# Adapter rows of the next group: B rows of two units gathered ahead, A rows through two buffers

**Trace summary.** How to read it: one execution, slowest core, us unless ns; L and a number is a source line. 1 busy time by engine, 2 the same in 40 slices (tenths; PEclk the granted TensorE clock), 3 DMA queues, 4 the chain that set the end, 5 groups by cost and what they waited for, 6 DMA issues and landing times. The chain is left out here.

```text
span 1259.6 us, 15414 instructions
## 1 busy us (share of the span) xinstructions
PE 1184.5 (94%) x5664; PEld 991.3 (79%) x5664; DVE 930.1 (74%) x1475; ACT 503.4 (40%) x873; POOL 217.6 (17%) x221
## 2 busy tenths in 40 slices
PE   0889999999989999999999999999999999999997
PEld 0678888887778878887888778878887888888786
DVE  8776765764889999738777885677778838777875
ACT  1322222243544445535333452533335525343343
POOL 5044237100000035411000232200003500000000
PEclk9889999999999999999999999999999999999999
DMA  8667877763267678523333684133348631333563
GB/s 290 206 197 239 252 244 235 265 225 129 92 226 250 211 266 319 178 75 88 101 92 115 225 299 163 34 101 92 101 136 283 218 124 52 97 88 107 192 233 126
DMA packets 120110, 219.41 MB, mean 174 GB/s; under 512 B 11234, under 2 KB 61538, under 8 KB 114275
## 3 DMA queue, kind: packets, MB, share of 16 engines
q1 hardware_dynamic: 114658, 210.02, 51.3%
q0 software_dynamic: 5376, 8.40, 2.0%
HBM read 172.08 MB, written 46.30 MB: 173 GB/s over the span
## 5 line engine op out<-in xcount | busy, mean ns | idle before, releaser
L717 POOL DMA_INDIRECT low_raw<-in_lora_a,ia_u x96 | 102.6, 1069 | 556.3 <-DVE at_r L1027 311.2
L1546 PE MATMUL bank_a<-z_r,w_r 128*128 128x512 f32 x672 | 161.9, 390 | 4.6 <-ACT s L969 4.6
L1546 PE MATMUL bank_d<-z_r,w_r 128*128 128x512 f32 x672 | 161.5, 389 | 3.0 <-DVE u L1468 3.0
L1546 PE MATMUL bank_c<-z_r,w_r 128*128 128x512 f32 x672 | 161.8, 390 | 1.0 <-DVE u L1449 1.0
L1546 PEld LDWEIGHTS bank_a<-z_r,w_r 128*128 128x128 f32 x672 | 125.6, 188 | 31.9 <-issue 6.2
L1546 PEld LDWEIGHTS bank_d<-z_r,w_r 128*128 128x128 f32 x672 | 126.1, 188 | 29.6 <-issue 3.4
L1546 PEld LDWEIGHTS bank_c<-z_r,w_r 128*128 128x128 f32 x672 | 125.9, 188 | 28.4 <-issue 2.2
L1027 DVE TENSOR_TENSOR w_r<-w_r 128x512 fp32r<-128x512 f32 x196 | 131.1, 686 | 0.9 <-ACT w_r L760 0.9
L760 ACT ACTIVATE act_r<-act 128x512 fp32r<-128x512 f32 x140 | 86.7, 628 | 75.6 <-PE bank_a L1546 29.8
L1027 DVE TENSOR_TENSOR act_r<-act,act_r 128x512 fp32r<-128x512 f32 x140 | 96.1, 689 | 26.0 <-ACT act_r L760 24.8
L760 ACT ACTIVATE w_r<-w_r 128x512 fp32r<-128x512 f32 x196 | 110.9, 620 | 4.5 <-DMA w_r<-gate_up_scratch 4.5
(11 more groups left out here) (247 smaller groups left out, 1935.6 us busy)
## 6 DMA issues: line engine op xcount, KB each, us to landing
w_r<-gate_up_scratch SPq DMA_DIRECT2D x84, 512.0 KB, 3.7
wdn<-down_split_scratch SPq DMA_DIRECT2D x28, 1024.0 KB, 5.7
wdn<-down_split_scratch SPq DMA_DIRECT2D x28, 768.0 KB, 5.4
toep<-kernel_scratch SPq DMA_DIRECT2D x32, 512.0 KB, 4.3
xa<-in_x_t SPq DMA_DIRECT2D x8, 1024.0 KB, 9.5
x_scratch<-x1t SPq DMA_DIRECT2D x8, 1024.0 KB, 6.5
res<-x_scratch SPq DMA_DIRECT2D x8, 1024.0 KB, 5.6
out_x<-res SPq DMA_DIRECT2D x8, 1024.0 KB, 5.0
```

Source lines behind the costliest of these rows:

```text
L717: pool.indirect_dma_start(dst, None, t["lora_a"], bass.IndirectOffsetOnAxis(ap=ia_u[:, sample:sample + 1], axis=0)).then_inc(a_in if g els ...
L1546: last = pe.matmul(out, wk[a], xk[b], start=start and n == 0, stop=stop and n == total - 1, skip_group_check=more)
```

**Timings so far.**

| what | value |
|---|---|
| time, median of 3 runs | 1263.0 us (1262.01 to 1264.06) |
| the profiled execution: its time, its span | 1261.47 us, 1259.6 us |
| TensorE matmuls busy | 1184.5 us (94% of the span) |
| VectorE, ScalarE, GpSimd busy | 930.1, 503.4, 217.6 us |
| granted TensorE clock, mean | 0.989 of full speed |
| GpSimd L717, A row gathers | 96, 1069 ns each; 556.3 us idle before them, 311.2 of it for the split of A rows |
| splits: ScalarE high part of `act_r`, VectorE low part | 628 ns, 689 ns each |
| software DMA queue (the gathers) | 8.40 MB, 2.0% of the DMA engines' span |
| down phases that prepare a next group, by TensorE | 462.8 to 534.0, 702.2 to 774.4, 942.6 to 1015.4 us |
| VectorE in the first of them | no idle time shown from 463.2 to 478.4 us |

**Task.**

```python
def _L1_cond_ref(x, adapter_ids, base_weight, base_bias, lora_A_w, lora_B_w):
    result = jnp.einsum('bsd,od->bso', x, base_weight) + base_bias
    A = lora_A_w[adapter_ids]          # one adapter per sample, rank 16
    Bw = lora_B_w[adapter_ids]
    h = jnp.einsum('bsd,brd->bsr', x, A)
    return result + jnp.einsum('bsr,bor->bso', h, Bw)

def _L1_ffn_ref(x, gate_w, gate_su, gate_sv, up_w, up_su, up_sv, down_w, down_su, down_sv):
    a = linear(x, gate_w * (gate_su @ gate_sv))
    b = linear(x, up_w * (up_su @ up_sv))
    return linear(jax.nn.silu(a) * b, down_w * (down_su @ down_sv))

x = x + ffn0(cond0(x))
x = x + _L1_ffn_ref(_L1_cond_ref(x, ...), ...)
```

**Change tried.** In `down`, the B rows of the next group's units 0 and 1 are split at steps 0 and 1 instead of 7 and 29. The A rows are split at steps 13, 21, 29 and 37 instead of 3, 15, 28 and 42, and alternate between the buffers `low_raw0` and `low_raw1`, each with its own semaphore. GpSimd gathers the B rows of units 0 and 1 first, then the A rows of all four units, then the B rows of units 2 and 3. The first output evacuations (C11) move one step later.

```diff
--- before.py
+++ after.py
@@ -70,13 +70,13 @@
 NGU = 2 * PAIRS
 
 XT_STEPS = (8, 9, 10, 11, 26, 30, 31, 33)
-AT_STEPS = (3, 15, 28, 42)
-BG_STEPS = (7, 29)
+AT_STEPS = (13, 21, 29, 37)
+BG_STEPS = (0, 1)
 
 T4_STEP = 12
 R21_STEPS, R12_STEPS = (22, 24), (23, 25)
 R22_STEPS, C22_STEPS = (32, 34), (35, 36)
-C11_STEPS, C21_STEPS = (37, 38), (43, 44)
+C11_STEPS, C21_STEPS = (38, 39), (43, 44)
 
 AT_SLOTS = (25, 26, 28, 30)
 
@@ -299,7 +299,7 @@
         out_out = [sem(f"out{n}_stored") for n in range(2)]
         idx_step = sem("row_index_step")
         idx_ready = sem("row_indices")
-        a_in = sem("adapter_a_in")
+        a_in = [sem(f"adapter_a{n}_in") for n in range(2)]
         a_first_in = [sem(f"first_adapter_a_in{n}") for n in range(UNITS)]
         b_in = [sem(f"adapter_b_in{n}") for n in range(2)]
         at_hi = sem("adapter_a_high")
@@ -399,7 +399,7 @@
 
         def b_home(g, u):
 
-            return (0, 1, 0, 1)[u] if g == 0 else (1, 1, 1, 0)[u]
+            return u % 2
 
         def b_count(g, u):
 
@@ -709,14 +709,14 @@
                 pool.tensor_tensor(c[3], block(n, 1, 2), c[1], ALU.subtract).then_inc(s_comb, 1)
 
             def gather_a(g, u):
-                if g:
-                    wait(pool, at_split, 4 * g + u)
+                if g and u >= 2:
+                    pool.wait_ge(at_split, UNITS * g + u - 1)
                 for s in range(8):
                     sample = GS * g + 8 * u + s
-                    dst = a_first[:, u, s] if g == 0 else low_raw[0][:, s * KD * RANK1:(s + 1) * KD * RANK1]
+                    dst = a_first[:, u, s] if g == 0 else low_raw[u % 2][:, s * KD * RANK1:(s + 1) * KD * RANK1]
                     pool.indirect_dma_start(dst, None, t["lora_a"],
                                             bass.IndirectOffsetOnAxis(ap=ia_u[:, sample:sample + 1], axis=0)
-                                            ).then_inc(a_in if g else a_first_in[u], 16)
+                                            ).then_inc(a_in[u % 2] if g else a_first_in[u], 16)
 
             def gather_b(g, u):
                 n = UNITS * g + u
@@ -742,17 +742,16 @@
                 pool.wait_ge(bg_split, UNITS * g)
                 if g == 1:
                     pool.wait_ge(dw_split, 3 * PAIRS)
+                gather_b(g, 0)
+                gather_b(g, 1)
+                pool.wait_ge(bg_split, UNITS * g + 1)
                 gather_a(g, 0)
-                gather_b(g, 0)
-                gather_a(g, 1)
-                pool.wait_ge(bg_split, UNITS * g + 1)
-                gather_b(g, 1)
-                gather_a(g, 2)
                 pool.wait_ge(bg_split, UNITS * g + 2)
-                gather_b(g, 2)
-                gather_a(g, 3)
-                pool.wait_ge(at_split, UNITS * g + 4)
-                gather_b(g, 3)
+                for u in range(1, UNITS):
+                    gather_a(g, u)
+                for u in (2, 3):
+                    pool.wait_ge(at_split, UNITS * g + u + 1)
+                    gather_b(g, u)
 
         @block_.scalar
         def _(act):
@@ -814,8 +813,8 @@
 
             def at_high(g, u):
                 if g:
-                    act.wait_ge(a_in, 128 * (UNITS * (g - 1) + u + 1))
-                    src = low_raw[0][:].rearrange("p (s k r) -> p k s r", k=KD, r=RANK1)
+                    act.wait_ge(a_in[u % 2], 128 * (2 * (g - 1) + u // 2 + 1))
+                    src = low_raw[u % 2][:].rearrange("p (s k r) -> p k s r", k=KD, r=RANK1)
                 else:
                     act.wait_ge(a_first_in[u], 128)
                     src = a_first[:, u].rearrange("p s (k r) -> p k s r", k=KD)
@@ -876,6 +875,8 @@
             def bg_high(g, u):
                 act.wait_ge(b_in[b_home(g, u)], 16 * b_count(g, u))
                 wait(act, z_full, 8 * g + (4 if u >= 2 else 0))
+                if (g, u) == (1, 0):
+                    act.wait_ge(dw_out, 80 * PAIRS)
                 high(bg_r[:, u % 2, 0], low_raw[b_home(g, u)][:]).then_inc(bg_hi, 1)
 
             def hm_high(g, u):
@@ -1251,7 +1252,7 @@
 
             def at_low(g, u):
                 dve.wait_ge(at_hi, UNITS * g + u + 1)
-                src = (low_raw[0][:].rearrange("p (s k r) -> p k s r", k=KD, r=RANK1) if g else
+                src = (low_raw[u % 2][:].rearrange("p (s k r) -> p k s r", k=KD, r=RANK1) if g else
                        a_first[:, u].rearrange("p s (k r) -> p k s r", k=KD))
                 low(at_r[g % 2][:, u, 1].rearrange("p k (s r) -> p k s r", r=RANK1), src,
                     at_r[g % 2][:, u, 0].rearrange("p k (s r) -> p k s r", r=RANK1)).then_inc(at_split, 1)
```

**Outcome.** About level: a run takes 0.33% less time than it did.

| | before | after |
|---|---|---|
| time, median of 10 runs each | 1263.22 us (1260.7 to 1266.59) | 1259.09 us (1256.84 to 1263.11) |
| ratio, 95% interval | | 0.9967 (0.9953 to 0.998) |
| the profiled execution: its time, its span | 1261.47 us, 1259.6 us | 1257.53 us, 1255.7 us |
| mean granted clock of that execution | 0.989 | 0.986 |
| VectorE, ScalarE, GpSimd busy | 930.1, 503.4, 217.6 us | 932.3, 505.4, 214.7 us |

What follows compares the result with a forecast made beforehand. The prediction took TensorE, busy 94% of the span, to set the time: 1263.0 less 4.3 us of idle plus 0.6 for early B splits, about 1259.5 us, 8 times in 10 between 1257.5 and 1262.5.

Steps and rivals of the forecast that it cites:

- lead: A copies in down: slack after issue of 5.2, 6.0, 6.8 and 7.7 us against a 5.7 us landing.
- The schedule of the gathers: GpSimd's A gathers in down: first unit starts near 470.5 us, the others follow at once into the other buffer.
- The half microsecond of stand that was allowed for: ScalarE at the A copies in down: at most half a microsecond of stand, which the hidden slots absorb.
- The rival, that the loads of down weights would lengthen the landings: Last three A units per group stand ScalarE 2.3 us, pass on 1 each: 1267.7 us; slower by over 0.2%: 0.06.
- The 4.3 us to be removed: TensorE's waits for hidden values in two banks, three down phases, 2.5 and 1.8 us: all expected to go.
- the hidden slots absorb most of a stand: Down phases: three hidden slots take up most of ScalarE's stand at A copies; the rest is TensorE's 4.3 us.
- The price of the two early B splits: VectorE at steps 0 and 1 of down: 2 x 0.6 us, mostly within its spare; 0.2 us TensorE idle a group.

**Why the prediction held, and which of its terms did not.**

The main cause of the measured 4.1 us: ScalarE no longer stands in front of A rows that have not landed. In the kernel before it stood 12.4 us in six such copies, at steps 15 and 42 of each down phase that prepares a group, and the hidden copies queued behind them reached TensorE late. The line of the kernel before, among ScalarE's waits:

```profile
ACT at_r L760 <- DMA low_raw<-in_lora_a,ia_u: 12.4, 6, 2.6
```

Over steps 7 to 48 (of 0 to 48 in `down`) of the three phases TensorE now needs 171.56 us instead of 177.62. With the A gathers of units 1 to 3 left out of the kernel before, and nothing moved, the same steps took 171.57 us and the kernel 1258.24; with the one buffer kept and only the steps of the splits moved, 171.36 us and 1259.07. The traffic of the gathers is not the cause: the kernel after took 171.55 us there with no A gather for the later groups at all, and 1259.48 in all.

**What removes the stand.** The forecast was that it takes lead (the rows land before ScalarE asks for them), and that the second buffer gives it. Lead was right. The second buffer is not needed for it by itself: the old single buffer with A splits at steps 3, 17, 29 and 45 and B splits at 7 and 27 gains as much. It is needed for the change's own even spacing of eight steps (10.9 us), since one unit's gathers and landing take longer than that: with these steps and one buffer the A copies of the first down phase came at 486.24, 501.76, 515.20 and 530.65 us, 13.4 to 15.5 us apart, and the kernel took 1297.71 us.

**The schedule of the gathers** was forecast from the old trace and came within 1.1 us: ends of issue at 480.5, 490.6, 500.7 and 510.7 us forecast, 480.32, 490.79, 500.90 and 511.72 measured; copies wanted at 485.7, 496.6, 507.5 and 518.4 forecast, at 485.41, 496.29, 507.21 and 518.09 measured. The half microsecond of stand that was allowed for did not come. The rival, that the loads of down weights would lengthen the landings until ScalarE stands, did not come either: before none of the twelve copies was ScalarE idle.

**The 4.3 us to be removed** were mis-sized: 6.06 us went from steps 7 to 48. The step that failed read TensorE's cost from the idle column alone, and took it that the hidden slots absorb most of a stand: of ScalarE's 12.4 us about half reached TensorE. Each wait hides some 0.3 us more, 0.16 as the modelled tail of the last matmul before it, the rest in the matmuls behind it (1.75 us in six waits).

**The price of the two early B splits**, forecast as 0.2 us a group, is 0.23 us in the first group (steps 2 to 6 took 7.15 us instead of 6.92, at full clock both). VectorE's timeline after the change, with the two splits in it:

```profile
469.06 0.69 DVE L1028 TENSOR_TENSOR bg_r<-low_raw,bg_r 128x512 fp32r<-128x512 f32 x1
469.67 0.69 DVE L1028 TENSOR_TENSOR act_r<-act,act_r 128x512 fp32r<-128x512 f32 x1
470.27 0.69 DVE L1486 TENSOR_TENSOR act<-act,t2s 128x512 f32<-128x512 f32 x1
470.87 0.69 DVE L1028 TENSOR_TENSOR bg_r<-low_raw,bg_r 128x512 fp32r<-128x512 f32 x1
471.47 0.73 DVE L1028 TENSOR_TENSOR act_r<-act,act_r 128x512 fp32r<-128x512 f32 x1
```

VectorE works without a gap, so the two B splits put the hidden splits behind them back; which of these TensorE then waited for is not shown. The kernel with one buffer, which has the same two early splits, took 7.11 us at full clock in its second such phase. In the third group both kernels started at the low clock, and there the splits cost nothing (8.41 against 8.55 us).

**A term was missing: the clock of the steps after TensorE's pause.** The forecast did not weigh it at all. 6.06 us less in steps 7 to 48 brought 4.1 us in the time. That the sum came out exact was luck, as this term offset the mis-sized one: 1259.5 us forecast, 1259.09 measured. The mean granted clock of the executions was 0.9865 before (median of 22) and 0.985 after (of 10). Among executions at 0.986 (those of before taken beside the experiments) the medians are 1263.43 us before (five) and 1257.53 after (three), 5.9 us apart; at 0.985 they are 5.6 apart (five and two), at 0.987 4.9 (five and one). So at equal clock most or all of the gain of steps 7 to 48 is there, and the missing 2 us are for the most part clock.

That the clock is lower is no accident of one trace: the mean over the 22 executions of before is 0.9865, and 0.9847, 0.9845, 0.9850 and 0.9842 in the kernel after, in the one with only the steps moved, and in the two that leave gathers out (37 executions). Within before and within after, 0.001 of mean clock goes with 0.8 to 0.9 us, so 0.0018 of it is about 1.6 us, an estimate from straight lines through these executions. In the traces steps 2 to 6 began at the low clock in one phase of four before and in 14 of 16 in these four kernels (three, four, three and four), the last group's phase among them, whose work the change leaves as it was. Why kernels without the waits run at a lower mean clock stays open: no run here controls what sets the clock at that moment.

The Trainium skill says, in "TensorE: Matmul & The Clock Gate", section "Part 1: The HAM clock gate", that the gate keeps its own time, which a kernel's start does not reset, so that the same kernel shows different numbers of slow matmuls from run to run. What this trace shows fits that: in one execution of the kernel before, a pause of 2.36 us was followed by five steps in 6.94 us at a granted clock of 1.00 in one phase, and in 8.55 us at 0.80 in the next. The shift of the mean over many executions is a different matter, and stays unexplained.

**What to carry to other kernels.**

An in-order engine that copies data just landed is also the gate for all work queued behind it: compare the end of issue plus the landing time with the moment when the engine will ask, and move the asking or the issue until there is lead; here four numbers in two lists of steps gained as much as the second buffer. Read the cost of a wait of TensorE from start to start of whole stretches, not from the idle column: 4.3 us of idle were 6.06 us of time. Before comparing two traces, compare their granted clocks and look at the first steps after each pause: a trace can be 1.5 us better or worse per pause, and take as much as the change gives. Then compare the mean clocks over many executions, to see whether that is luck.

**What the runs showed of the hardware.**

- How long the rows of a unit took to land went with how busy the DMA engines were. ScalarE, standing ready, copied them 5.7 us after the end of the last gather's issue where these were 0.99 busy (484.4 to 490.0 us of the kernel before), 3.2 us after it where they were 0.84 busy (524.5 to 527.7), and 1.5 us after it in the kernel with one buffer, where they were 0.12 and 0.08 busy (513.7 to 515.2, 529.2 to 530.7). The Trainium skill's page "DMA: Bandwidth & Descriptors", section "Anatomy of one DMA — SWDGE (gpsimd) path", gives 2.0 us plus bytes divided by 436e3 for one such DMA, an estimate of 2.1 us for the 32 KB of one gather. From the start of the last gather's issue to the copy the traces show 2.4 to 2.5 us with the DMA engines nearly idle, and 6.6 us with them 0.99 busy.
- An indirect gather of 128 rows of 256 bytes mostly takes GpSimd 0.94 us and 0.30 us to the next; the first after a wait takes 1.15 to 1.25, single ones up to 2.2 us.
- In the kernel with one buffer, pauses of TensorE of 4.1 to 4.3 us were followed by 2.7 to 3.0 us at a granted clock of 0.50 (754.27 to 757.27 us, 532.66 to 535.38, 782.75 to 785.47). Pauses of 2.36 us were followed by such a stretch in some phases and not in others. In the kernel before the pauses of 0.15 to 1.22 us left it at 1.00.
